# Attention over two layers: half of the key blocks of p turned by VectorE and DMAs, half on TensorE

### What does this kernel compute?

```python
xn = group_norm(x, gamma, beta)
q, k, v = [conv1x1(xn, w_, b_).reshape(N, Cc, L) for w_, b_ in ((wq, bq), (wk, bk), (wv, bv))]
scores = einsum('ncl,ncm->nlm', q, k) * scale
weights = softmax(scores, axis=-1)
attn = einsum('nlm,ncm->ncl', weights, v).reshape(N, Cc, H, W)
x = x + conv1x1(attn, wo, bo)
# layer 1: scores = theta' phi, softmax, out = g attention, x + W out
```

### Which lines change?

Of the 8 key blocks of a quarter, blocks 0 to 3 are transposed on TensorE as before. Blocks 4 to 7 of p (512 keys) are turned in 32x32 squares by VectorE into a staging tile that lies in `acc`; SyncE then issues 16 DMAs a quarter, each of 64 KB in runs of 512 bytes, that bring the squares to their partitions. ScalarE copies what landed (high part) and GpSimd makes the low part. The columns of such a block stand in another order (by squares), and the exponential writes its two halves into two tiles. The products follow three blocks behind (`PV_LAG = 3`). The spread weights and the final sum of GpSimd follow the new order, and `acc` is zeroed after the last group.

```diff
-PV_LAG = 2
+PV_LAG = 3
+VIA_PE = 4
+VIA_DMA = MT - VIA_PE
+SQ = 32
+NA = P // SQ
+DMA_KEYS = VIA_DMA * P
+STAGE = NT * DMA_KEYS
+LANDED = 16 * NA * NA
+T32_AT = [{2: 0, 3: 1, 5: 2, 7: 3}] * (NQ - 1) + [{2: 0, 3: 1, 6: 2, 7: 3}]
+DMA_HI_AT = {5: (4, 5), 6: (6,), 7: (7,)}
...
+            def regroup(b, g):
+
+                gi = Groups(sp, b, g, NG)
+                for q in range(NQ):
+                    i = q % 2
+                    sp.wait_ge(s_st[i], squares_staged(gi, q, NT - 1))
+                    for a in range(NA):
+                        for to in range(NA):
+                            src = staged[i][a * SQ:(a + 1) * SQ, :].rearrange("p (n k x) -> p n k x", k=NA, x=P)
+                            dst = landed[i][to * SQ:(to + 1) * SQ, :].rearrange("p (n k x) -> p n k x", k=NA, x=P)
+                            sp.dma_start(dst[:, :, a, :], src[:, :, to, :]).then_inc(s_land[i], 16)
...
+                    if j < VIA_PE:
+                        transpose(q, j)
...
-                pv(NM - 2)
+                for n in range(NM - PV_LAG, NM - 1):
+                    pv(n)
                 weights(2)
                 pv(NM - 1)
...
+                def landed_hi(n):
+                    q, j = n // MT, n % MT
+                    if j == VIA_PE:
+                        act.wait_ge(s_land[q % 2], squares_landed(gi, q))
+                    act.wait_ge(s_pv[n % PT_RING], gi(NM // PT_RING, CREDIT + n // PT_RING))
+                    act.activation(pth[n % PT_RING], landed[q % 2][:, (j - VIA_PE) * N:(j - VIA_PE + 1) * N],
+                                   ACT.Copy).then_inc(s_hi, 1)
...
-                    hi(n)
+                    if j < VIA_PE:
+                        hi(n)
+                    for i in DMA_HI_AT.get(j, ()):
+                        landed_hi(q * MT + i)
...
+            def squares(q, t):
+
+                out = staged[q % 2].rearrange("p (k t j) -> p k t j", t=NT, j=SQ)[:, :, t, :]
+                return dve.transpose(out, p_sent[t % 2].rearrange("p (k j) -> p k j", j=SQ))
...
+                def stage_next(q, t):
+                    u = U_G0 + score_use_0(q, t)
+                    wait_given_up(dve, uses, u)
+                    if t == 0:
+                        dve.wait_ge(s_land[(q + 1) % 2], squares_landed(gi, q - 1))
+                    if t == NT - 1:
+                        dve.wait_ge(s_dlo, gi(NQ * VIA_DMA, q * VIA_DMA + DLO_CREDIT))
+                    squares(q + 1, t).then_inc(s_st[(q + 1) % 2], 1)
...
+            def landed_lo(gi, q):
+
+                for j in range(VIA_PE, MT):
+                    n = q * MT + j
+                    pool.wait_ge(s_hi, gi(NM, n + 1))
+                    pool.tensor_tensor(ptl[n % PT_RING], landed[q % 2][:, (j - VIA_PE) * N:(j - VIA_PE + 1) * N],
+                                       pth[n % PT_RING].bitcast(F32), ALU.subtract).then_inc(s_dlo, 1)
```

More of the change, by code:

```diff
@@ L46 @@
 PT_RING = 4
-PV_LAG = 2
+PV_LAG = 3
[6 more added lines that the diff above has]
+LANDED = 16 * NA * NA
+DLO_CREDIT = 1
+T32_AT = [{2: 0, 3: 1, 5: 2, 7: 3}] * (NQ - 1) + [{2: 0, 3: 1, 6: 2, 7: 3}]
+DMA_HI_AT = {5: (4, 5), 6: (6,), 7: (7,)}
+T32_PROLOGUE = {("v", 0): (0,), ("v", 1): (1,), ("v", 3): (2, 3)}
 WHOLE = (0, 1)
@@ L166, in build, with p_both @@
         ghl = [r[:, o + i * N:o + (i + 1) * N].rearrange("p (t c) -> p t c", t=NT) for i in range(2)]
[L169 to L173, removed]
+        own = NT * VIA_PE * P
+        o_p, o_s = L, L + 2 * own
+        o_l = o_s + 2 * DMA_KEYS
+        o_o = o_l + 2 * STAGE
+        fx = sb("work", [P, o_o + 4 * QW])
+        f = fx[:, 0:NQ * L].rearrange("p (q t n) -> p q t n", q=NQ, t=NT)
+        xc = fx[:, 0:L]
+        p_own = [fx[:, o_p + i * own:o_p + (i + 1) * own].rearrange("p (t n) -> p t n", t=NT) for i in range(2)]
+        p_sent = [fx[:, o_s + i * DMA_KEYS:o_s + (i + 1) * DMA_KEYS] for i in range(2)]
+        landed = [fx[:, o_l + i * STAGE:o_l + (i + 1) * STAGE] for i in range(2)]
+        osb = fx[:, o_o:o_o + 2 * QW]
+        wb = fx[:, o_o + 2 * QW:o_o + 4 * QW]
+        def p_both(i, t):
+            first, second = o_p + i * own + t * VIA_PE * P, o_s + (t % 2) * DMA_KEYS
+            return fx[:, first:first + 2 * (second - first)].rearrange("p (h d) -> p h d", h=2)[:, :, 0:DMA_KEYS]
         xr = sb("x_residual", [P, L + N])
@@ L176, in build @@
         xs = sb("x_stage", [P, N])
-        zeros = sb("zeros", [P, N])
+        staged = [acc[:, i * STAGE:(i + 1) * STAGE] for i in range(2)]
+        zeros = sb("zeros", [P, P])
         gsb = sb("g_rows", [P, NT * CI])
@@ L238, in build @@
         s_lo = [sem(f"pt_lo{i}") for i in range(2)]
+        s_st = [sem(f"squares_staged{i}") for i in range(2)]
+        s_land = [sem(f"squares_landed{i}") for i in range(2)]
+        s_dlo = sem("landed_lo")
         s_pv = [sem(f"pv_done{i}") for i in range(PT_RING)]
@@ L323, in pool_copy, with squares_staged, squares_landed, by_square @@
             return nc.gpsimd.tensor_tensor(dst, src, n, ALU.add)
+        def squares_staged(gi, q, t):
+            return gi(2 * NT, (q // 2) * NT + t + 1)
+        def squares_landed(gi, q):
+            return gi(2 * LANDED, (q // 2 + 1) * LANDED + CREDIT)
+        def by_square(a):
+            return a.rearrange("p (a t j) -> p a t j", a=NA, t=NT)
         def load_weights(eng, some):
@@ L339, in _ @@
         def _(sp):
-            for s in (*s_free, *s_lo, *s_oev, *s_pv, *s_t, *s_pvs, *s_acc, s_pr, s_h1, s_h2):
+            for s in (*s_free, *s_lo, *s_oev, *s_pv, *s_t, *s_pvs, *s_acc, s_pr, s_h1, s_h2, *s_land):
                 sp.sem_inc(s, CREDIT)
+            sp.sem_inc(s_dlo, DLO_CREDIT)
             sp.sem_inc(s_out, 16 * CREDIT)
@@ L365, in _ @@
             with sp.Fori(0, B - 1) as b:
+                with sp.Fori(0, NG) as g:
+                    regroup(b, g)
                 end_of_batch(b, b + 1)
@@ L368, in _ @@
                 load_residual(b + 1)
+            with sp.Fori(0, NG) as g:
+                regroup(B - 1, g)
             end_of_batch(B - 1, 0)
@@ L405, in group_0, with transpose @@
                 gi = Groups(pe, b, g, NG)
-                def transpose(n):
-                    if n % MT == 0:
-                        for u in [U_G0 + score_use_0(n // MT - 1, t) for t in (2, 3)] if n else PREV_LAST:
+                def transpose(q, j):
+                    if j == 0:
+                        for u in [U_G0 + score_use_0(q - 1, t) for t in (2, 3)] if q else PREV_LAST:
                             wait_given_up(pe, uses, u)
-                    pe.wait_ge(s_lo[n % 2], gi(NM // 2, CREDIT + n // 2))
+                    m = q * VIA_PE + j
+                    pe.wait_ge(s_lo[m % 2], gi(NQ * VIA_PE // 2, CREDIT + m // 2))
                     for t in range(NT):
-                        ins = pe.transpose(t_bank[n % 2][:, t * P:(t + 1) * P],
-                                           p0[(n // MT) % 2][:, t, (n % MT) * P:(n % MT + 1) * P], ident[:, :])
-                    ins.then_inc(s_t[n % 2], 1)
+                        ins = pe.transpose(by_square(t_bank[m % 2])[:, :, t, :],
+                                           p_own[q % 2][:, t, j * P:(j + 1) * P], ident[:, :])
+                    ins.then_inc(s_t[m % 2], 1)
                 def pv(n):
@@ L420, in pv @@
                         pe.wait_ge(s_oev[q % 2], gi(2, CREDIT + q // 2))
-                    pe.wait_ge(s_lo[n % 2], gi(NM // 2, CREDIT + n // 2 + 1))
+                    if j < VIA_PE:
+                        m = q * VIA_PE + j
+                        pe.wait_ge(s_lo[m % 2], gi(NQ * VIA_PE // 2, CREDIT + m // 2 + 1))
+                    else:
+                        pe.wait_ge(s_dlo, gi(NQ * VIA_DMA, DLO_CREDIT + q * VIA_DMA + j - VIA_PE + 1))
                     ob, c = o_bank[q % 2], slice(n * P, (n + 1) * P)
@@ L436, in weights @@
                     u = U_G0 + w_use(j, last)
-                    pe.wait_ge(s_wx, gi(1, 1))
+                    pe.wait_ge(s_wx, gi(NT, NT))
                     pe.wait_ge(s_free[u % 2], uses.before(u))
@@ L447, in group_0 @@
                     q, j = n // MT, n % MT
-                    transpose(n)
+                    if j < VIA_PE:
+                        transpose(q, j)
                     if n == W_STEP:
@@ L651, in _, with exp0 @@
             load_weights(act, w[1::2])
-            def exp0(home, t, nm, z, dst):
-                act.activation(dst, home.bank[:, :], ACT.Exp, bias=nm, accum_out=z).then_inc(home.s_free, 1)
+            def exp0(home, t, nm, z, i):
+                scores = home.bank[:, :].rearrange("p (h d) -> p h d", h=2)
+                act.activation(p_both(i, t), scores, ACT.Exp, bias=nm, accum_out=z).then_inc(home.s_free, 1)
             def phi_hi(b, c):
@@ L673, in hi @@
                 def hi(n):
-                    act.wait_ge(s_t[n % 2], gi(NM // 2, CREDIT + n // 2 + 1))
+                    m = n // MT * VIA_PE + n % MT
```

(57 more changed lines are left out.)

### Where does the old version spend its time?

How to read it: one execution, slowest core, us unless ns; L and a number is a source line. 1 busy time by engine, 2 the same in 40 slices (tenths; PEclk the granted TensorE clock), 3 DMA queues, 4 the chain that set the end, 5 groups by cost and what they waited for, 6 DMA issues and landing times.

```text
span 3543.4 us, 49211 instructions
## 1 busy us (share of the span) xinstructions
PE 3384.2 (96%) x15368; PEld 2459.7 (69%) x15368; DVE 2703.9 (76%) x3409; ACT 2258.3 (64%) x3785; POOL 873.8 (25%) x1365
## 2 busy tenths in 40 slices
PE   6999999999899999999989999999998999998998
PEld 5878785555678887556568878756556788875665
DVE  6767767888677767888867667779886677668888
ACT  4666666666466666666546666666655666666664
POOL 1121213333111121333302112233330212124333
PEclk9999999999999999999999999999999999999999
DMA  1000000000100000000010000000001000000001
GB/s 54 0 0 0 0 1 1 0 0 23 49 0 0 0 0 1 1 0 0 30 43 0 0 0 0 1 1 0 0 36 37 0 0 0 0 1 1 0 0 48
DMA packets 8634, 28.83 MB, mean 8 GB/s; under 512 B 2786, under 2 KB 3426, under 8 KB 8034
## 3 DMA queue, kind: packets, MB, share of 16 engines
q1 hardware_dynamic: 7296, 27.53, 2.1%
q10 hardware_dynamic: 1250, 0.23, 0.0%
HBM read 19.37 MB, written 8.39 MB: 8 GB/s over the span
## 4 chain that ended last, share of the span: by engine, by line
PE 78%; DVE 11%; issue 7%; ACT 3%; POOL 1%; DVEq 0%; SPq 0%; ACTq 0%; DMA 0%; POOLq 0%
PE score_slot L394 20%; PE bank_pair L413 13%; PE bank_pair L545 8%; PE score_slot L485 7%; PE bank_pair L423 7%; PE bank_pair L425 7%; PE bank_pair L424 7%; DVE st L873 5%; PE bank_pair L555 3%; DVE acc L938 2%; DVE operands_r L945 1%; PE score_slot L441 1%; ACT work L666 1%; PE score_slot L589 1%; PE score_slot L524 1%
## 5 line engine op out<-in xcount | busy, mean ns | idle before, releaser
L882 DVE TENSOR_TENSOR operands_r<-bank_pair,operands_r 128x512 fp32r<-128x512 f32 x1024 | 706.8, 691 | 542.9 <-ACT operands_r L676 539.2
L676 ACT ACTIVATE operands_r<-bank_pair 128x512 fp32r<-128x512 f32 x1024 | 612.2, 598 | 601.9 <-PE bank_pair L413 595.5
L394 PE MATMUL score_slot<-operands_r 128*128 128x512 f32 x3072 | 841.3, 409 | 9.8 <-ACT work L655 9.2
L666 ACT ACTIVATE work<-score_slot,st 128x1024 f32<-128x1024 f32 x488 | 544.4, 1115 | 407.4 <-DVE st L873 399.3
L485 PE MATMUL score_slot<-operands_r 128*128 128x512 f32 x1952 | 621.9, 441 | 42.0 <-ACT work L666 33.9
L873 DVE TENSOR_REDUCE st<-score_slot 128x1 f32<-128x1024 f32 x488 | 596.1, 1221 | 82.3 <-PE score_slot L485 73.3
L413 PE MATMUL bank_pair<-ident,work 128*128 128x128 f32 x4096 | 616.5, 273 | 2.2
L912 DVE TENSOR_REDUCE st<-score_slot 128x1 f32<-128x1024 f32 x496 | 606.0, 1222 | 14.0 <-PE score_slot L394 7.2
L394 PEld LDWEIGHTS score_slot<-operands_r 128*128 128x128 f32 x3072 | 540.7, 189 | 108.7 <-ACT work L655 10.0
L413 PEld LDWEIGHTS bank_pair<-ident,work 128*128 128x128 f32 x4096 | 504.6, 140 | 155.9 <-DVE operands_r L882 30.1
L655 ACT ACTIVATE work<-score_slot,st 128x1024 f32<-128x1024 f32 x512 | 569.3, 1112 | 32.9 <-DVE st L912 23.8
(11 more groups left out here) (145 smaller groups left out, 2992.6 us busy)
## 6 DMA issues: line engine op xcount, KB each, us to landing
work<-in_x SPq DMA_DIRECT2D x20, 512.0 KB, 5.8
x_residual<-in_x SPq DMA_DIRECT2D x4, 2048.0 KB, 7.8
out<-x_residual SPq DMA_DIRECT2D x16, 512.0 KB, 3.4
wk_sb<-wk_t ACTq DMA_DIRECT2D x1, 64.0 KB
wo_sb<-wo_t ACTq DMA_DIRECT2D x1, 64.0 KB
wq_sb<-wq_t SPq DMA_DIRECT2D x1, 64.0 KB
wv_sb<-wv SPq DMA_DIRECT2D x1, 64.0 KB
wth_sb<-theta_w_t ACTq DMA_DIRECT2D x1, 32.0 KB
```

The lines of the kernel that those rows point to most:

```text
L394: ins = mm(s[:, c * N:(c + 1) * N], a[:, t * P:(t + 1) * P], kk[:, q * QW + c * N:q * QW + (c + 1) * N], start=first, stop=last)
L666: act.activation(f[:, q, t, :], home.bank[:, :], ACT.Exp, bias=nm1[:, q, t:t + 1], accum_out=z1[:, q, t:t + 1]).then_inc(home.s_free, 1)
L676: act.activation(pth[n % PT_RING], t_bank[n % 2], ACT.Copy).then_inc(s_hi, 1)
L882: dve.tensor_tensor(ptl[n % PT_RING], t_bank[n % 2], pth[n % PT_RING].bitcast(F32), ALU.subtract).then_inc(s_lo[n % 2], 1)
```

### What were the times without the change?

| What | Value |
|---|---|
| time, median of 3 runs | 3542.41 us |
| span of the profiled execution | 3543.4 us |
| TensorE busy | 3384.2 us (96%) |
| VectorE, ScalarE, GpSimd busy | 76%, 64%, 25% |
| L413 transposes of p on TensorE | x4096 |
| L676 copy of ScalarE (high part), 128x512 | 598 ns, x1024 |
| L882 difference of VectorE (low part), 128x512 | 691 ns, x1024 |
| L912 maximum of a score tile, VectorE | 1222 ns |
| L655 exponential of a score tile, ScalarE | 1112 ns |
| TensorE busy from 200 to 260 us (layer 0) | 59.93 of 60.00 us |

### What was predicted before the run?

The prediction took a once-per-quarter ring through SyncE's sixteen DMAs, about 14.1 us against 14.5 us before, as the bound. About 0.5 us a quarter over 128 quarters gave some 62 us, so 3,480 us, between 3,400 and 3,680 us.

### Faster or slower?

Run time went up by 5.2%.

After the change the kernel takes 3726.36 us (median of 4 runs, 3717.61 to 3732.55 us) against 3542.45 us before; the ratio is 1.0516, with a 95% interval of 1.05 to 1.0533. It is 184 us slower.

The account below looks back on a forecast made before the run.

Parts of the forecast that it names:

- gain of 62 us: Over 128 quarters of the keys: about 0.5 us saved a quarter on average, some 62 us in all.
- the ring: Once per quarter: last exponential, VectorE's squares, sixteen DMAs, ScalarE's copies, next last exponential; forecast at about 14.1 us.
- the transposes set the pace before: Layer 0: TensorE works nearly without a gap and sets the pace; a quarter of the keys lasts about 14.5 us.
- 230 us of them go: TensorE in 128 quarters: four transpose groups fewer in each, about 0.45 us apiece, at most 230 us.
- a ring takes over as the limit: Each quarter: a ring of about 14.1 us replaces TensorE, at about 12.7 us, as the limit.
- the 0.4 us a plain quarter: Plain quarter: of the 1.8 us taken off TensorE, only 0.4 us stays as gain.
- the ends of the groups bring no large loss: Group ends: last products wait for GpSimd's low parts, but the old drain was exposed too; no extra gain, no large loss.
- The side case: Sixteen DMAs' issues and landings take 12.5 us, not 10.6 us; ring 16 us, time about 3,720 us; slower had chance 0.41.
- TensorE, at 12.7 us, is the next limit: Plain quarter after the change: TensorE's work lasts about 12.7 us, behind the ring's 14.1 us.

### Why was the prediction wrong?

The prediction was a gain of 62 us, to 3,480 us, between 3,400 and 3,680 us; the kernel took 3726.36 us, 184 us more than before. The side and the range were both missed.

The main cause of the outcome is the ring through SyncE's queue. Once a quarter of the keys (128 times in the kernel) the last exponential must be squared by VectorE, sixteen DMAs must be issued one after another, land and be copied, before the next last exponential may run. In the trace of the kernel after, this ring closes every 14.85 us in a plain quarter (one that neither opens nor closes a group of four): 11.74 us from the first issue to the last landing, and 3.1 us for two copies, the exponential and the square. With eight of the sixteen DMAs left out the kernel took 3535.56 us, 191 us less. With all sixteen issued but half the data in each, it took 3694.98 us, 31 us less: it is the number of issues, at 0.645 us each, that costs most.

A plain quarter took 14.84 us before the change, so there the ring takes back all that TensorE gave up, and no more. The 184 us were lost elsewhere: at the ends of the groups, at the start of an image and ahead of layer 1.

- **That the transposes set the pace before, and that 230 us of them go: right as far as the trace shows.** Before, TensorE was busy 59.93 of 60.00 us in layer 0. After, its transposes of p are halved to 2048, and its own work in a plain quarter is 13.04 us (14.85 us less the 1.81 us that it waits), 1.8 us less than before, as was forecast.
- **That a ring takes over as the limit: right. Its length, put at 14.1 us against 14.5 us for the quarter before, is the first step that failed.** The prediction took 0.54 us an issue from loads whose issues lay between 0.46 and 0.67 us, and had 10.6 us to the last landing; measured are 0.645 us and 11.74 us. The rest of the ring was put at 3.5 us and was 3.1 us. The quarter before was misread: it lasted 14.84 us. So the 0.4 us a plain quarter that were forecast are nothing, and with them goes the whole gain of 62 us, which was 0.5 us a quarter, raised from 0.4 without a reason given. That by itself would have left the time where it was.
- **That the ends of the groups bring no large loss, and nothing else does: the step that made the kernel slower.** The prediction put these at nothing. A group takes 2.7 us more than before (64.26 us against 61.55 us), all of it in two steps (a step is the time from the last exponential of one quarter to that of the next). The step over the end of a group takes 18.06 us (16.68 us before): the ring closes there too, and its part outside the DMAs is 6.4 us and not 3.1 us. The first step of the next group takes 16.55 us (15.19 us before); here it was TensorE's granted clock, 0.90 on average in that step: after one end of a group at which the clock stayed at 1.00, the same step took 15.13 us. With half of the DMAs left out the two steps took 15.97 and 15.37 us. The first group of an image took 10.6 us more; with half of the DMAs left out 2.8 us of that stayed (the sums came at 123.11 us, 120.36 us before), and what holds this rest was not taken apart. And the staging tile lies in `acc`, so its zeroing moved from beside the last group to ahead of layer 1; the prediction did not mention it. With the zeroing put behind the staging of x and its wait made later, the kernel took 3677.07 us: 49 us, 12 us an image, are this one order.
- **The side case that was given, 12.5 us for issues and landing and 3,720 us, came near the measured time by luck.** It has a ring of 16 us in every quarter, and by the prediction's own 14.5 us it comes to 3,734 us; the plain ring was 14.85 us, and the losses at the ends, at the start and ahead of layer 1 filled up the sum.
- **That TensorE, at 12.7 us, is the next limit behind the ring: wrong.** Its own work is 13.04 us, and with half of the DMAs left out the quarter was still 14.16 us. Behind the ring stood a chain of exponential, copy of a sum, copy of a landed block, low part on GpSimd and product, in which TensorE waited 1.12 us. Making the low parts for a quarter of the columns cut nothing while the ring was there (3720.98 us), but with half of the DMAs gone it brought the quarter to 13.7 us. So a shorter ring alone does not bring the 1.8 us that the transposes freed.

The two losses that were measured one at a time, 191 us and 49 us, are 240 us; the kernel lost 184 us. If they add, which no run shows, 56 us of the 230 us that TensorE gave up would have reached the time. With half of the DMAs, short low parts and the moved zeroing together the kernel took 3450.89 us, still 139 us above 3542 - 230 = 3312 us; about 0.65 us a plain quarter above TensorE's own work is a part of this, and the rest was not taken apart.

The Trainium skill ("DMA: Bandwidth & Descriptors", section "Issuing engines are not separate DMA queues") says that the sequencer's time to start a DMA is usually small beside the DMA itself. This trace does not bear that out for 64 KB: an issue with its gap takes 0.645 us where the DMA has landed 2.0 us after its issue began, about a third of it, and sixteen issues take 10.25 us in a row.

### What carries over to other kernels?

Work that is moved off the limiting engine is worth its busy time only if the detour closes more quickly than the period that it replaces: add up the ring (last producer, issues, landing, consumers, next producer) and compare it with the period before, and if the two are within a tenth of each other, forecast no gain. Measure the old period in the trace (here 14.84 us, not 14.5 us), and add the ring up again at the ends of a loop, where the order of the steps is another. Many small DMAs from one queue cost their number times the issue, here 16 x 0.645 us, with 32 KB in each as with 64 KB; count issues before bytes. When a buffer is borrowed for staging, look for what its clearing or first use is pushed behind.

### What did the runs show of the hardware that was not expected?

- An issue of a DMA on SyncE took 0.60 us and a gap of 0.04 us with 128 runs of 512 bytes and with 64 runs alike; 32 KB landed in 1.9 us and 64 KB in 2.0 us. The Trainium skill ("DMA: Bandwidth & Descriptors", section "Anatomy of one DMA — SWDGE (gpsimd) path") puts the fixed part of a DMA at about 2.0 us, there for GpSimd's queue; SyncE's landings in this trace agree with that number.
- VectorE's 32x32 transpose of 128x512 fp32 took 0.70 us in the median while GpSimd stood idle and 0.71 us while it worked; GpSimd's differences of that size took 1.28 us, no longer than its sum of 1.30 us before. No slowing of either by the other was seen.
- After TensorE had stood about 2 us at the end of a group (its last product started at 316.00 us, the next work at 318.36 us), its granted clock fell; the windows of the kernel after (us, busy times by engine, then PEclk, DMA share and GB/s) show 0.57 of full speed as the mean of 4 us, in part at the lower level of 1.2 GHz:

```profile
316.00:319.00 3.00, 1.03 (x5) 0.32 (x3) 0.98 (x2) 3.00 (x6) 2.32 (x2) 1.00 0.00 0
319.00:323.00 4.00, 4.00 (x11) 2.74 (x11) 0.71 (x1) 2.26 (x4) 2.69 (x3) 0.57 0.14 33
```

  Products that start 0.23 us apart elsewhere started 0.43 us apart there. At one of the seven ends between the groups of the first image the clock stayed at 1.00, though TensorE had stood as long (1.95 us), and the trace thereby gives the price of a fall. The windows view for the first step of a group, with a fall and without:

```profile
382.90:399.45 16.55, 16.02 (x68) 11.57 (x66) 10.49 (x15) 10.88 (x19) 8.01 (x5) 0.90 0.27 63
447.12:462.25 15.13, 14.60 (x68) 10.71 (x66) 10.50 (x15) 10.87 (x19) 8.02 (x5) 1.00 0.30 69
```

  The step is 1.42 us longer with the fall. Of the 28 such steps of the four images, 20 took 16.5 to 16.6 us, five 15.1 to 15.2 us and three 18.1 us or more; what the 23 took above 15.14 us adds up to about 38 us, an estimate of the clock's share in the 184 us at these places. With half of the DMAs left out all 28 took 15.4 us, and the mean granted clock of the run was 0.99 where it was 0.97 after the change: a part of what the ring cost came through the clock.
